# A transformer kernel's layer roots moved to GpSimd, its two gelus put side by side, and its dense products regrouped over the attention units

## What was changed

- The inverse roots of the layer norms and of c's squared lengths are made by GpSimd, with three Newton steps from an integer guess: 14 linked small instructions for each.
- c is now made tokens by features (six products of 192 columns, two at a time in a bank), squared on GpSimd, summed on VectorE, scaled on GpSimd and then transposed in TensorE. Before, it was made features by tokens, and a product with a block matrix summed the squares.
- The second half's hidden features have a buffer of their own. Both halves' first products come ahead of the two gelus, which follow each other, and the last values' products ahead of them are put behind them in the order.
- All phases form one order. The events behind a phase's last unit are interleaved with the next phase's first units.
- Dense events stand only at odd units, those that a values' product follows. The phases' ends of the dense work are as before.

The diff, cut:

```diff
     for half in range(2):
-        for m in range(NM):
+        for m in range(NM if half == 0 else NM - 2):
             for c in range(2):
                 yield item(0.64, "f1", m, half, c)
             if half == 0 and m < 3:
                 yield item(0, "addb", "bo2", m)
-        yield from (gap(1.5), item(0, "ge", half), gap(4))
-        for tiles in (((0, 1), (2,)), ((3,), (4, 5)))[half]:
-            for k in range(3 * len(tiles)):
-                yield item(0.64, "f2", half, tiles, k)
+    yield from (gap(1), item(0, "ge", 0))
+    for m in (NM - 2, NM - 1):
+        for c in range(2):
+            yield item(0, "f1", m, 1, c)
+    yield item(0, "ge", 1)
+    for n, (half, tiles) in enumerate(((0, (0, 1)), (0, (2,)), (1, (3,)), (1, (4, 5)))):
+        for k in range(3 * len(tiles)):
+            yield item(0 if n == 0 and k < 4 else 0.64, "f2", half, tiles, k)
...
+def product_items(o, m, n):
+    for half in range(2):
+        for c in range(2):
+            yield item(0.64, "cf", o, m, half, c, n)
+
+
+def split_items(o, m):
+    for piece in range(3 if o == "q" else 2):
+        yield from (item(0, "split", o, m, piece), gap(0.7))
+    yield item(0, "store", o, m)
+
+
 def pre_items(s, n, loads, first):
     yield from transpose_items("X", n)
-
-    def product(o, m):
-        for half in range(2):
-            for c in range(2):
-                yield item(0.64, "cf", o, m, half, c, n)
-
-    def split(o, m):
-        for piece in range(3 if o != "k" else 2):
-            yield from (item(0, "split", o, m, piece), gap(0.7))
-        yield item(0, "store", o, m)
-
-    yield from product("c", 0)
-    yield from product("c", 1)
-    yield from product("q", 0)
+    for t in range(NT):
+        yield item(0.64, "cn", t, n)
+        if t % 2:
+            yield item(0, "cs", t // 2)
+            if t > 1:
+                yield item(0, "cd", t // 2 - 1)
+    yield from (gap(2), item(0, "cd", 2), item(0, "cr"))
+    for pair in range(3):
+        yield item(0, "cm", pair)
+    yield from product_items("q", 0, n)
+    yield from product_items("q", 1, n)
+    yield from split_items("q", 0)
+    yield from product_items("k", 0, n)
+    yield from split_items("q", 1)
     for m in range(2):
         for half in range(2):
-            yield item(0.64, "nm", m, half)
-    for m in range(2):
-        yield from (item(0, "ne", m), gap(0.6))
-    yield from split("q", 0)
-    yield from split("c", 0)
-    yield from product("k", 0)
-    yield from split("c", 1)
-    if loads:
-        yield item(0, "ldc", 0)
-    yield from product("q", 1)
-    yield from split("k", 0)
-    yield from product("k", 1)
-    for t in range(NT):
-        yield item(0.64, "vp", t, n)
-    yield from split("q", 1)
-    yield from split("k", 1)
+            yield from (item(0.33, "ct", m, half), gap(0.5))
+        if m == 0:
+            yield item(0, "store", "c", 0)
+            if loads:
+                yield item(0, "ldc", 0)
+            yield from split_items("k", 0)
+            yield from product_items("k", 1, n)
+    yield item(0, "store", "c", 1)
     if loads:
         yield item(0, "ldc", 1)
         yield item(0, "ldc", 2)
+    yield from split_items("k", 1)
+    for t in range(NT):
+        yield item(0.64, "vp", t, n)
     if first:
...
+    def ordered(self):
+
+
+        early, late = defaultdict(list), defaultdict(list)
+        at = 0
+        for i, phase in enumerate(PHASES):
+            steps, dense = ORDER[phase.kind]
+            cost = sum(item[0] for item in dense if item[0] is not None)
+            gaps = sum(item[1] for item in dense if item[0] is None)
+            rate = cost / (DENSE_END[phase.kind] - gaps) if steps else 1.0
+            assert rate > 0, (phase, gaps)
+            place, x, behind = defaultdict(list), 0.0, 0
+            for c, what in dense:
+                if c is None:
+                    x += what
+                else:
+                    place[int(x) // 2 * 2 + 1].append((i, *what))
+                    x += c / rate
+            for n in range(max(len(steps), max(place) + 1)):
+                step = [(i, *event) for event in (steps[n] if n < len(steps) else ())]
+                if any(event[1] == "unit" for event in step):
+                    behind = n + 1
+                elif not steps or n < DENSE_END[phase.kind]:
+                    early[at + n] = late.pop(at + n, []) + early[at + n]
+                early[at + n] += [event for event in step if event[1] not in ("av", "evac")] + place[n]
+                late[at + n] += [event for event in step if event[1] in ("av", "evac")]
+            at += behind if steps else max(place) + 1
+        order = [event for n in range(max(max(early), max(late)) + 1) for event in early[n] + late[n]]
+        for k in [k for k, event in enumerate(order) if event[1:3] == ("ge", 0)]:
+            order = self.held(order, k)
+        return order
+
+    @staticmethod
+    def held(order, k):
+
+        units = [event[2] for event in order[max(k - 60, 0):k] if event[1] == "unit"]
+        avs = [n for n in range(max(k - 60, 0), k) if order[n][1] == "av"]
+        avs = [n for n in avs if units and order[n][2] >= units[-1] // 2 - 3]
+        if not avs or any(event[1] == "unit" and event[2] == 0 for event in order[avs[0]:k]):
+            return order
+        moved = [event for event in order[avs[0]:k] if event[1] in ("av", "evac", "norm")]
+        stay = [event for event in order[avs[0]:k + 1] if event[1] not in ("av", "evac", "norm")]
+        return order[:avs[0]] + stay + moved + order[k + 1:]
 
...
+            elif event == "cn":
+                t, n, use = x
+                v.wait_ge("w_first", 0)
+                pe_tokens(v, t, Wqkcv[:, :, 2 * D:3 * D], n, use)
+            elif event == "ct":
+                m, half, use = x
+                v.wait_ge("cm_pool", half + 2)
+                bank = v.bank(use)
+                for t in range(3):
+                    last = v.eng.transpose(PS[0:FC, bank, t * P:(t + 1) * P],
+                                           T2[:, 3 * half + t, m * FC:(m + 1) * FC], idf[:])
+                v.inc(last, "ring_ps")
...
-                elif event == "ne":
-                    m, = x
-                    v.wait_ge("ln_act", 2 * m + 2)
-                    v.inc(act.activation(SQ[:, m, :], SQ[:, m, :], ACT.Exp, scale=-0.5), "rs_act")
-                elif event == "ge":
-                    half, = x
-                    v.wait_ge("h_dve", NM * (half + 1))
-                    v.inc(act.activation(HT, HT, ACT.Gelu), "gelu_act")
...
-                elif event == "ln_r":
-                    nln += 1
-                    eps = NORMS[x[0]][4]
-                    v.wait_ge("lnv_dve", nln)
-                    v.inc(act.activation(SD[:], MV[:, :, 1], ACT.Ln, bias=EPS[:, eps:eps + 1]), "lnl_act")
-                    v.wait_ge("lnl_act", nln)
-                    v.inc(act.activation(SD[:], SD[:], ACT.Exp, scale=-0.5), "lnr_act")
...
+            elif event == "ct":
+                m, half, use = x
+                v.wait_abs("ring_ps", use.fills)
+                v.wait_ge("y2_dve", v.per["y2_dve"])
+                wait_stored(v, "c", m)
+                v.inc(act.activation(half_of(parts(v, "c", m)[:, 0], half), PS[0:FC, use.bank, 0:HALF], ACT.Copy),
+                      "chh_act")
+            elif event == "ge":
+                half, = x
+                v.wait_ge("h_dve", NM * (half + 1))
+                v.inc(act.activation(HT[half], HT[half], ACT.Gelu), "gelu_act")
...
+            elif event == "cn" and use.last:
+                t, n, use = x
+                bank = from_bank(use, "cn_dve")
+                v.wait_ge("w_first", 0)
+                v.inc(dve.tensor_tensor(T2[:, t - 1:t + 1, :], pair_view(bank), row_bc(bcrow[:], 2), ALU.add), "cn_dve")
+            elif event == "cd":
+                pair, = x
+                squares = SQT[:, 2 * pair:2 * pair + 2, :].rearrange("p t d -> p (t d)").rearrange(
+                    "p (a d h) -> p a h d", a=4, d=DH)
+                v.wait_ge("cs_pool", pair + 1, "cm_pool", 0)
+                v.inc(dve.tensor_reduce(NORM2[:, 4 * pair:4 * pair + 4, :], squares, AX.X, ALU.add), "cd_dve")
+            elif event == "ct":
+                m, half, use = x
+                high, low = (half_of(parts(v, "c", m)[:, k], half) for k in range(2))
+                v.wait_ge("chh_act", 2 * m + half + 1)
+                v.inc(dve.tensor_tensor(low, PS[0:FC, use.bank, 0:HALF], high, ALU.subtract), "ch_dve")
...
-            if o == "c":
-                if piece == 0:
-                    v.wait_ge("f_act", fills[f"{o}{m}"])
-                    v.wait_ge("rs_act", m + 1)
-                    state["sp"] = v.step(dve.tensor_tensor(f, f, SQ[:, m, :], ALU.mult))
-                elif piece == 1:
-                    room()
-                    v.wait_ge("dve_step", state["sp"])
-                    state["sp"] = v.step(dve.tensor_copy(high, f))
```

(243 more changed lines are left out.)

945 lines of the change are left out of this document (424 added, 521 removed).

## The program it belongs to

```python
for i in range(L):                                  # L = 4
    q, k, v, c = (heads(x @ W[i] + b[i]) for W, b in ((Wq, bq), (Wk, bk), (Wv, bv), (Wc, bc)))
    cn = jnp.linalg.norm(c, axis=-1, keepdims=True)
    s1 = 1.0 - jnp.einsum('bhld,bhrd->bhlr', c, c) / (cn * jnp.swapaxes(cn, -1, -2)) + eye
    s2 = jnp.einsum('bhld,bhrd->bhlr', q, k) * scale
    p = BETA * softmax(s1) + (1.0 - BETA) * softmax(s2)
    ctx = jnp.einsum('bhlr,bhrd->bhld', p, v).transpose(0, 2, 1, 3).reshape(B, S, D)
    attn_out = layer_norm(ctx @ Wo[i] + bo[i] + x, g1[i], b1[i])
    h = jax.nn.gelu(attn_out @ Wi[i] + bi[i], approximate=False)
    x = layer_norm(h @ Wo2[i] + bo2[i] + attn_out, g2[i], b2[i])
```

## Where the time went without the edit

| | before |
|---|---|
| median of 3 runs | 5842.21 us (5825.86 to 5869.68) |
| profiled execution, its span | 5860.37 us, 5858.5 us |
| TensorE matmuls busy | 4873.0 us (83%) |
| VectorE busy | 2998.2 us (51%) |
| ScalarE busy | 2794.5 us (48%) |
| exps on ScalarE | 2592 of 809 ns, 2021.9 us |
| ScalarE's table loads in the layers (exp, ln, gelu) | 274 of 1283 ns |
| mean granted TensorE clock | 0.864 |

### Profiler output for the unedited kernel

The page is one execution under the profiler, slowest core; times in us unless marked ns, Lnnn a source line. Parts: engine busy times, 40 slices in busy tenths (PEclk is TensorE's granted clock), DMA queues, the critical chain, the costliest instruction groups (busy, mean ns, idle before and its releaser), DMA issues. The chain is left out here.

```text
span 5858.5 us, 71875 instructions
## 1 busy us (share of the span) xinstructions
PE 4873.0 (83%) x27966; PEld 1973.3 (34%) x27966; DVE 2998.2 (51%) x7385; ACT 2794.5 (48%) x3652; POOL 133.1 (2%) x140
## 2 busy tenths in 40 slices
PE   1588888888888879898888888888888889896685
PEld 1122323232232335444232322323223344443453
DVE  3355555555555665543655655555555655543112
ACT  1375565656556533232666565565665613132110
POOL 2000000000000000000000000000000000000311
PEclk9798889888898879878898998989889879677898
DMA  4520211202112031311111020210202131412242
GB/s 170 189 66 1 62 42 39 62 14 66 29 34 80 5 70 36 71 31 55 45 42 42 21 79 4 59 58 23 62 14 66 20 56 42 77 37 77 83 106 76
DMA packets 240183, 323.52 MB, mean 55 GB/s; under 512 B 66231, under 2 KB 219811, under 8 KB 236528
## 3 DMA queue, kind: packets, MB, share of 16 engines
q1 hardware_dynamic: 220848, 257.40, 16.4%
q10 hardware_dynamic: 12864, 52.67, 2.6%
q0 software_dynamic: 6144, 9.02, 0.8%
HBM read 186.54 MB, written 136.84 MB: 55 GB/s over the span
## 5 line engine op out<-in xcount | busy, mean ns | idle before, releaser
L1029 ACT ACTIVATE E<-PS 128x768 f32<-128x768 f32 x2592 | 2021.9, 809 | 1929.7 <-PE PS L833 1444.1
L1207 DVE TENSOR_REDUCE MX<-PS 128x1 f32<-128x384 f32 x2304 | 1204.4, 550 | 1031.8 <-PE PS L864 1026.0
L847 PE MATMUL PS<-E,VV 128*32 128x384 f32 x10368 | 1242.9, 552 | 5.4 <-ACT E L1029 4.9
L864 PE MATMUL PS<-AK,AQ 64*128 64x384 f16 x2880 | 815.9, 372 | 195.3 <-DVE MX L1204 46.5
L833 PE MATMUL PS<-AQ,AK 64*128 64x384 f16 x2880 | 518.7, 359 | 105.8 <-ACT E L1029 81.4
L833 PE MATMUL PS<-CLR 64*128 64x384 f16 x2304 | 412.8, 359 | 214.6 <-ACT E L1029 188.4
L833 PEld LDWEIGHTS PS<-AQ,AK 64*128 64x128 f16 x2880 | 138.7, 95 | 847.0 <-ACT E L1029 460.8
L1204 DVE TENSOR_REDUCE MX<-PS 128x3 f32<-128x384 f32 x576 | 301.7, 552 | 232.9 <-PE PS L871 166.0
L927 PE MATMUL PS<-XT,Wqkcv 96*96 96x384 f32 x816 | 380.3, 560 | 39.2 <-DVE MX L1207 32.8
L847 PEld LDWEIGHTS PS<-E,VV 128*32 128x32 f32 x10368 | 218.1, 113 | 475.5 <-issue 455.3
L833 PEld LDWEIGHTS PS<-CLR 64*128 64x128 f16 x2304 | 111.3, 95 | 783.0 <-ACT E L1029 472.9
(11 more groups left out here) (197 smaller groups left out, 4622.8 us busy)
## 6 DMA issues: line engine op xcount, KB each, us to landing
scratch_PDI<-PARTS SPq DMA_DIRECT2D x220, 288.0 KB, 3.3
CLR<-scratch_PDI SPq DMA_DIRECT2D x136, 192.0 KB, 3.8
scratch_XD<-DW ACTq DMA_DIRECT2D x12, 1914.0 KB, 30.3
DW<-scratch_XD SPq DMA_DIRECT2D x32, 576.0 KB, 6.6
AK<-scratch_PDI SPq DMA_DIRECT2D x80, 192.0 KB, 3.4
AQ<-scratch_PDI SPq DMA_DIRECT2D x80, 192.0 KB, 3.7
CLR<-scratch_PDI SPq DMA_DIRECT2D x136, 96.0 KB, 2.7
w<-in_W SPq DMA_DIRECT2D x16, 768.0 KB, 5.6
```

The lines of the kernel that those rows point to most:

```text
L847: last = v.eng.matmul(PS[32 * j:32 * j + 32, AVB, 0:HALF], VV[:, v.attn, kt, (g * G + j) * (DH + 1):(g * G + j) * (DH + 1) + 32], half_of( ...
L864: last = v.eng.matmul(out, AQ[rows(par), pair, qt * P:(qt + 1) * P], AK[rows(par), pair, half * HALF:(half + 1) * HALF], start=True, stop= ...
L1029: v.inc(v.eng.activation(halves(exp_tile(u)), src, ACT.Exp, bias=bias, scale=scale), "e_act")
L1207: v.inc(dve.tensor_reduce(MX[:, half, h * NT + qt:h * NT + qt + 1], src, AX.X, ALU.max), "max_dve")
```

## Expected

TensorE sets the layers' pace, losing time to waits, mostly for exps, and half clock. Gains of 170, 18.3, 60, 180 and 30 us, together about 460, less 80 for new waits, net 380: about 5460 us, likely 5270 to 5680.

## Measured

Faster: a run takes 3.0% less time than it did.

The changed kernel took 5666.27 us, median of 4 runs (5660.48 to 5677.85), against 5838.59 us before (now also a median of 4). The ratio is 0.970, with a 95% interval of 0.9658 to 0.9741. It is faster by 172 us, where 380 were forecast.

A forecast was written before the change was run, and what follows sets the result against it.

The forecast's parts named there:

- new waits: TensorE waits behind GpSimd's linked norm instructions and for VectorE's maxima on three banks, counted as an 80 us cost.
- waits for exps and for c's logarithms: TensorE's waits for ScalarE: 170 us of 269.7 for exps to go, and the 18.3 us for c's logarithms.
- TensorE busy: less work, less half clock: TensorE's work to fall by 60 us, less half-clock running to give about 180 us.
- overlapped phase ends: Interleaving the ends of phases with the next phases' starts, counted as worth 30 us.
- the table loads of the roots: With roots on GpSimd only gelus switch ScalarE's table; some 240 loads of 1283 ns leave the exps' path.
- GpSimd's linked instructions: 14 per norm, VectorE standing still behind them in its order; part of the 80 us of new waits.
- products bunched on three banks: Two units' dense products at once make TensorE wait for VectorE's maxima; part of the 80 us.
- c's chain: 18.3 us of logarithm waits go; block-matrix product (75.8 us) goes, transposes and smaller products take back most.
- Half clock: TensorE runs at half clock after a wait; less of it should give about 180 us.
- The other side: GpSimd root some 8 us, 54 norms cost 540 us against 460: about 5920 us; slower by over 1%: 0.07.

## Looking back

### Why the prediction had the direction and not the size

The forecast was 5460 us: TensorE would wait less for ScalarE and run less at half clock, worth 460 us, and new waits would cost 80. It was 5666 us, the right direction with less than half of the fall. TensorE's account by the two traces, with 5858.5 and 5676.0 us of span:

| | forecast | by the traces |
|---|---|---|
| waits for exps and for c's logarithms | -188 us | -251 us (298 to 47, over all lines) |
| TensorE busy: less work, less half clock | -240 us | -347 us, with some 131 us from longer rows of products |
| overlapped phase ends | -30 us | none that a run shows |
| new waits | +80 us | +415 us |
| sum | -380 us | -182 us |

The 415 us are what the change of the span (-182) leaves beside the first two rows. The 131 us come from a run with the dense events at every unit again: TensorE was busy for 4656.7 us there and stood still for 961.1 us, where the changed kernel has 4525.6 and 1150.4 us. The prediction counted the regrouping only as a cost; it gave back most of its cost in this way.

**The main cause of the gain is the place of the gelus.** With the gelus apart as before, no values' products put behind them, and all else as changed, the kernel took 5825.6 us, 0.997 of the kernel before, so that nearly all of the 3.0% is gone. With the gelus together and as many units of gap as that version has, put behind the second products, it took 5586.5 us, 0.954; so the gelus' place, with the products put beside them, is the cause, and not the room that it leaves. It pays twice: one pair of table loads for two gelus (32 loads in the run instead of 60), and, in the trace, 8.5 us of ScalarE's absence in which TensorE has products that need no exp, so that its clock stays at 1.00.
The Trainium skill (ScalarE: Activation LUTs, "Table sets: the hidden batching unit") asks to batch activations by table set; this case agrees, with the two gelus between one load and one reload. The Trainium skill (ScalarE: Activation LUTs, "What ACT_TABLE_LOAD costs") also prices each switch at a load of 1283 ns and a drain of about 1380 ns; the trace has the 1283 ns, but no such drain: an exp ends at 1429.77 us, the load runs from 1429.79 to 1431.07, and the gelu starts at 1431.08.

**The direction was right in part by luck.** The prediction credited the fall of the exps' waits to the table loads of the roots, and expected what was left of these waits, about 100 us, at the gelu pairs. It was the other way round. Sorted by what ScalarE did during a wait and in the 2 us ahead of it, the 275 us of TensorE's waits for exps in the kernel before hold 132 us behind gelus, 75 us behind the norms' roots and 20 us behind c's. Of the 47 us after, none is behind a gelu. With the gelus kept apart, everything else in the change was worth 0.3%.

**The step that failed is the size of the new waits.** The prediction named both of their sources, GpSimd's linked instructions and products bunched on three banks, and counted 80 us for them. They came to some 415 us, nearly all of it here: TensorE's waits that a maximum on VectorE ended grew by 305 us (from 172 to 477; the rows for the maxima and the dense products share three banks), those for a norm's result by 70 us, those for the reload of the maxima into the queries' rows by 43 us. The three runs on them:

- *Bunched products.* With dense events at every unit again, the kernel took 5601.3 us (0.957), and the waits for maxima fell from 477 to 349 us. With only the products and transposes at odd units it took 5682.9 us (0.971), so it is these, and not the small events beside them, that cost. That the three banks are what they wait for is a reading of the waits; no run varied the number of banks.
- *The roots on GpSimd.* The prediction took 240 table loads that leave ScalarE for a gain. For the roots it is a loss as placed: with the roots of the norms and of c on ScalarE again, and 142 loads back, the kernel took 5598.7 us (0.956). TensorE's waits for exps rose by 77 us, but those for maxima and for the norms' results fell by 162 us. A root of 14 linked instructions takes 3.9 us on GpSimd. On ScalarE it takes 1.8 us from the variances on, since the first load mostly runs ahead of them (in 43 of 54 norms it ended before they came). VectorE waits for the root in its order, 120 us in all against 47 us before, and the maxima, the banks and TensorE wait behind it.
- *Room for the root.* With three more units between a root and its first use, the kernel took 5550.8 us (0.949), and VectorE's wait fell from 120 to 41 us. So GpSimd can carry the roots, where the order hides their latency. How much of the 2.1% the root alone gives is open: the gap also spreads the norm out, and the roots on ScalarE were not run with it. Ten units of gap elsewhere in the layer gave 1.6% with VectorE's wait still at 115 us. That run gained mostly in TensorE's busy time (65 us, against 39 us of standstill), the room for the root mostly in standstill (102 us, against 22 us).

**c's chain** was rightly counted as a gain, as far as the kernel before shows it. There, a copy in place of c's logarithms (c's roots then not computed) took 5766.6 us, 0.985. Logarithms alternated with exps, and each switch took a load. The waits fell by 38 us and TensorE's busy time by 51 us. In the changed kernel c's chain was not tried alone.

**The overlapped phases**, counted with 30 us, gave nothing: with the phases one behind the other again the kernel took 5678.5 us, 0.970.

**Half clock** was rightly taken as what follows a long standstill. In one norm of the changed kernel TensorE stood still for 7.1 us; in it the granted clock fell to 0.50 (the stretch from 1380 to 1384 us), the lower of its two levels (1.2 of 2.4 GHz), and the values' products after it took 1.51 us instead of the 0.85 us at 1.00. That is the Trainium skill's account too (TensorE: Matmul & The Clock Gate, "Part 1: The HAM clock gate"), two states with the lower one after idling. What the prediction did not count is that it works the same way for the new waits, as this norm shows.

**The other side.** The strongest way to a slower kernel was GpSimd's root at some 8 us. The root was half of that, and VectorE's extra wait 73 us over 54 norms (120 less 47), 1.4 us each and not 5.

These effects are not a sum: each run takes back one part with the others in place.

### What to carry to other kernels

Before an operation is moved to free a busy engine, ask who waits for its result in order, and compare the time from the input's arrival to the result. The 142 table loads cost ScalarE time, but VectorE, on which TensorE's banks depend, got the root sooner. When a long instruction on one engine can't be avoided, give the engine behind it a stock of work that doesn't need it, and place that work right there in the order. And count the events that share a small ring of buffers per stretch, not on average: rows of four products kept TensorE busy for less time than pairs, but it waited longer than that for banks.

### What the runs showed of the hardware

- A GpSimd instruction on 6 columns takes 0.20 us, and a linked chain moves on by 0.28 us per instruction (14 in 3.9 us). On 384 columns GpSimd's square takes 0.83 us and its product with a broadcast 0.95 us, where VectorE's sum of two inputs of that size, one of them in PSUM, takes 0.56 us.
- A table load doesn't wait for the input of the function that it is for: with the roots on ScalarE, the load of the logarithm ended before the variances came in 43 of 54 norms (1351.74 against 1352.57 us in one of them).
- A logarithm followed by an exp took a table load each in this build (54 and 54 in the norms), though a set with both is listed in the Trainium skill (ScalarE: Activation LUTs, "Table sets: the hidden batching unit").
